# Half products of the next batch moved from ahead of the second pair of tiles to behind the pass over the values, in eight steps of a batch

### What does this kernel compute?

```python
def _L0_attn_ref(x, ln_g, ln_b, w_qkv, b_qkv, w_rel, w_out, b_out):
    ...
    xn = (x - mu) * jax.lax.rsqrt(var + LN_EPS) * ln_g + ln_b
    qkv = (xn @ w_qkv + b_qkv).reshape(b, t, 3, H, hd)
    ...
    scores = jnp.einsum('bhqd,bhkd->bhqk', q, k) * scale
    ...
    attn = jax.nn.softmax(scores + bias, axis=-1)
    out = jnp.einsum('bhqk,bhkd->bhqd', attn, v)
    out = jnp.transpose(out, (0, 2, 1, 3)).reshape(b, t, dim)
    return out @ w_out + b_out
...
def _reference_tuple_inner(x, W_r, W_k, W_v, mu_r, mu_k):
    ...
    r = jax.nn.sigmoid(jnp.einsum('btc,dc->btd', xr, W_r))
    k = jnp.einsum('btc,dc->btd', xk, W_k)
    k_act = jnp.square(jax.nn.relu(k))
    out = r * jnp.einsum('btc,dc->btd', k_act, W_v)
...
x = L0_attn_x
xn = _layernorm(x, axis=-1)
x = x + _L0_attn_ref(xn, ...) + _L0_ffn_ref(xn, ...)
```

### Which lines change?

Two kinds of entries in `PLAN` move. In steps 1, 3, 7, 8, 9, 11, 12 and 13 the half product goes from place 0 (behind the first pair) to place 1 (behind the second pair, and in the middle batches also behind `av`). The transposes `o1` and `o2`, which only the last batch runs, go from place 1 to place 2. The reads of `v.b` and `out.b` on ScalarE and VectorE move with them. Half products in steps 2, 4, 10 and 14 stay at place 0.

```diff
 PLAN = {
     0: [("xaT", "next"), None, None],
-    1: [("q.a", "next"), None, None],
+    1: [None, ("q.a", "next"), None],
     2: [("q.b", "next"), ("m1", "this"), None],
-    3: [("k.a", "next"), None, None],
+    3: [None, ("k.a", "next"), None],
     4: [("k.b", "next"), ("inv", "prev"), None],
     5: [("xnT", "next"), ("o0", "end"), None],
     6: [None, ("m2", "this"), None],
-    7: [("v.a", "next"), None, None],
-    8: [("v.b", "next"), None, None],
-    9: [("kf.a", "next"), ("o1", "end"), None],
+    7: [None, ("v.a", "next"), None],
+    8: [None, ("v.b", "next"), None],
+    9: [None, ("kf.a", "next"), ("o1", "end")],
     10: [("kf.b", "next"), ("m3", "this"), None],
-    11: [("out.a", "prev"), None, None],
-    12: [("out.b", "prev"), None, None],
-    13: [("r.a", "next"), ("o2", "end"), None],
+    11: [None, ("out.a", "prev"), None],
+    12: [None, ("out.b", "prev"), None],
+    13: [None, ("r.a", "next"), ("o2", "end")],
     14: [("r.b", "next"), ("m0", "next"), None],
     15: [("kv", "next"), None, None],
 }
```

### Where does the old version spend its time?

The page is one execution under the profiler, slowest core; times in us unless marked ns, Lnnn a source line. Parts: engine busy times, 40 slices in busy tenths (PEclk is TensorE's granted clock), DMA queues, the critical chain, the costliest instruction groups (busy, mean ns, idle before and its releaser), DMA issues.

```text
span 444.0 us, 9764 instructions
## 1 busy us (share of the span) xinstructions
PE 418.8 (94%) x2640; PEld 183.3 (41%) x2640; DVE 357.6 (81%) x694; ACT 329.8 (74%) x646; POOL 184.2 (41%) x315
## 2 busy tenths in 40 slices
PE   6889998999999999999999999999999999988895
PEld 4754332343444343443444343443445343433332
DVE  6779998788887888888887888888887887989811
ACT  2124876688788888788788887788788887878783
POOL 3584353544524571535424471535434471330100
PEclk9999999899999999999999999999999999999999
DMA  7576341113512242213511242214421242221000
GB/s 192 127 211 195 113 166 38 53 63 139 176 51 66 106 144 98 83 63 146 167 61 59 100 148 94 83 63 152 161 72 49 99 159 83 83 66 53 1 27 24
DMA packets 32864, 44.78 MB, mean 101 GB/s; under 512 B 5763, under 2 KB 13315, under 8 KB 32845
## 3 DMA queue, kind: packets, MB, share of 16 engines
q1 hardware_dynamic: 31925, 43.43, 30.3%
q10 hardware_dynamic: 920, 1.12, 1.0%
HBM read 20.12 MB, written 23.04 MB: 97 GB/s over the span
## 4 chain that ended last, share of the span: by engine, by line
PE 84%; DVE 6%; SPq 2%; DMA 2%; issue 2%; ACT 2%; ACTq 0%; DVEq 0%
PE max_ps L607 31%; PE av_ps L643 29%; PE sh_ps L541 8%; PE sc_ps L631 5%; PE sh_ps L548 5%; DVE maxima L905 5%; PE sh_ps L536 2%; PE sh_ps L584 2%; SPq L330 2%; DMA K<-scratch 1%; ACT probs L739 1%; PE max_ps L631 1%; PE av_ps L664 1%; DMA rel_sb<-rel_in 1%; DMA scratch<-parts_k 1%
## 5 line engine op out<-in xcount | busy, mean ns | idle before, releaser
L905 DVE TENSOR_REDUCE maxima<-max_ps 128x1 f32<-128x512 f32 x512 | 321.3, 684 | 57.4 <-PE max_ps L607 56.3
L739 ACT ACTIVATE probs<-sc_ps 128x512 f32<-128x512 f32 x500 | 271.2, 605 | 61.9 <-PE sc_ps L631 59.2
L607 PE MATMUL max_ps<-K,Q 48*128 48x512 f32 x512 | 194.3, 449 | 8.8 <-DVE maxima L905 7.1
L631 PE MATMUL sc_ps<-Q,K 50*128 50x512 f32 x500 | 188.7, 452 | 0.0
L607 PEld LDWEIGHTS max_ps<-K,Q 48*128 48x128 f32 x512 | 85.2, 184 | 135.3 <-DVE maxima L905 114.8
L643 PE MATMUL av_ps<-probs,V 128*32 128x512 f32 x1024 | 137.2, 608 | 1.7 <-ACT probs L739 1.6
L631 PEld LDWEIGHTS sc_ps<-Q,K 50*128 50x128 f32 x500 | 82.6, 184 | 4.3 <-ACT probs L739 0.8
L1068 POOL TENSOR_TENSOR V<-v_stage,row_sb 128x32 f32<-128x32 f32 x128 | 27.8, 252 | 65.5 <-PE av_ps L643 50.2
L643 PEld LDWEIGHTS av_ps<-probs,V 128*32 128x32 f32 x1024 | 20.4, 108 | 35.3 <-ACT probs L739 27.4
L1018 POOL TENSOR_SCALAR res<-res_next 128x512 f32<-128x512 f32 x8 | 4.9, 618 | 51.5 <-issue 51.5
L750 ACT COPY o_raw<-av_ps 128x512 f32<-128x512 f32 x31 | 18.2, 587 | 8.4 <-PE av_ps L643 4.7
(11 more groups left out here) (99 smaller groups left out, 373.6 us busy)
## 6 DMA issues: line engine op xcount, KB each, us to landing
o_scratch<-o_raw SPq DMA_DIRECT2D x28, 256.0 KB, 2.1
Q<-scratch SPq DMA_DIRECT2D x64, 96.0 KB
K<-scratch SPq DMA_DIRECT2D x62, 96.0 KB
scratch<-parts_q SPq DMA_DIRECT2D x7, 512.0 KB, 2.7
scratch<-parts_k SPq DMA_DIRECT2D x7, 512.0 KB, 2.7
scratch<-parts_q SPq DMA_DIRECT2D x7, 256.0 KB, 2.9
scratch<-parts_k SPq DMA_DIRECT2D x7, 256.0 KB, 3.0
oC<-o_scratch SPq DMA_DIRECT2D x7, 256.0 KB, 3.6
```

The costliest lines, as they stand in the source:

```text
L607: nc.tensor.matmul(max_ps[:, bank(tile), :], Q[part, head // 2, i * P:(i + 1) * P], K[part, head // 2, :], start=True, stop=True).then_inc ...
L631: nc.tensor.matmul(score_ps(tile, b), K[part, head // 2, kt * P:(kt + 1) * P], Q[part, head // 2, :], start=True, stop=True).then_inc(scor ...
L739: nc.scalar.activation(probs[:, (4 * s + i) % RING, :], score_ps(4 * s + i, b), ACT.Exp, scale=SCALE).then_inc(probs_ready, 1)
L905: nc.vector.tensor_reduce(maxima[:, g % 2, 0, hg % 2, 0, col:col + 1].bitcast(fp32), max_ps[:, bank(tile), :], AX.X, ALU.max, negate=True) ...
```

### What were the times without the change?

| | before |
|---|---|
| median of 3 runs | 447.07 us (444.06 to 448.24) |
| profiled execution, own time | 445.81 us |
| its span | 444.0 us |
| TensorE matmul busy | 418.8 us (94%) |
| VectorE busy | 357.6 us (81%) |
| ScalarE busy | 329.8 us (74%) |
| GpSimd busy | 184.2 us (41%) |
| chain that ended last, by engine | PE 84%; DVE 6%; SPq 2%; DMA 2%; issue 2%; ACT 2% |

### What did the forecast say?

TensorE's order was taken to bound the middle batches. Each move adds 0.63 us and gives back 0.25 us; 48 x 0.38 = 18 us slower gives 465 us, 8 times in 10 between 457 and 470 us.

### What happened to the run time?

New time over old: 1.0434, so slower.

The changed kernel took 466.92 us (median of 4 runs, 465.09 to 472.72), against 447.65 us before (4 runs): 1.0434 times as long, 95% interval 1.0367 to 1.05. The ratio compares fast runs alone; the run of 472.72 us had a mean granted clock of 0.982. The profiled execution took 465.09 us, with a span of 463.3 us against 444.0 us. Its mean granted clock was 1.000 against 0.996 before: before, the clock was lower for a few microseconds of the first batch (0.93 from 70 to 80 us, 0.74 from 80 to 84 us) and 1.00 in all six middle batches.

What follows compares the result with a forecast made beforehand.

Steps and rivals of the forecast that it cites:

- the same mechanism: Middle batches: a half product at place 0 fills most of a bank wait, behind the pass none; 0.38 us net a move.
- The price behind the pass over the values: At place 1 of middle batches, a half product covers no wait and adds its full 0.63 us.
- The price at place 0: From a step's third pair to the next step's second, a half product costs 1.53 - 1.28 = 0.25 us.
- The step that was too even: All six middle batches: TensorE's order bounds them, and each of 48 moves gives back the same 0.25 us.
- The smaller terms: Later reads may add a few tenths per batch; first and last batches change by about 1 us at most.
- The other side: Middle steps: banks return early, four pairs run unwaited, one switch saved; 0.08 us less a step, near 443 us; over 1% faster: 0.04.

### Why was the prediction right, and where one step was too even?

**The main cause.** The change made the kernel 4.3% slower because it moved half products out of a spot where TensorE would mostly have waited anyway, ahead of a tile whose bank of PSUM was not free yet, into one where it would not. Behind the pass over the values a half product costs its full 0.63 us. Ahead of the second pair, leaving it out shortened the time from one pass to the next by 0.00 to 0.45 us only. Eight moves add 8 x 0.63 = 5.04 us to a batch; the batch grew by 3.18 us, so 1.86 us came back, 0.23 us a move. Over six batches that is 19.06 of the 19.3 us of span. About 0.4 of the 3.18 us came by another path, a moved read on ScalarE, told below. The forecast was 465 us, by the same mechanism; the changed kernel took 466.92 us.

**The price behind the pass over the values** was forecast as the 0.63 us between the start of a half product and the next tile. It measured 0.64 us there in the changed kernel's timeline, and leaving six of the eight half products out of the changed kernel took 0.62 to 0.65 us from each of the six stretches, though the next stretch took one of these gains back. No dear change between kinds of product showed, nor a cheap one.

**The price at place 0** was forecast as 0.25 us, from one step that had no half product and waited 0.32 us for a bank. In the changed kernel the same wait of mostly 0.31 us stands in step after step: TensorE's idle time for VectorE's reductions rose from 7.1 us in 21 waits to 21.5 us in 64. The Trainium skill, "Perfetto Trace Analysis", section "Optimization Strategy", says that the same gap repeating on the engine that should be saturated can mean too few buffers for the next tile. The trace agrees, with three banks for the max tiles and 57 of these 64 waits between 0.28 and 0.32 us; no run had more banks.

**What shows that it is the bank.** With reductions and exponentials shortened to 128 of 512 columns in both kernels, so that banks come back early, leaving place 0 gave back 0.56, 0.65 and 0.65 us in three stretches where it had given 0.17, 0.45 and 0.27 us at full size. There the half product costs the same at both places, and the move costs nearly nothing. A stretch without any half product fell from 2.71 to 2.31 us by the shortening, one with a half product at place 0 stayed at 2.95 us. Both kinds of tiles were shortened at once; that the bank is VectorE's is read from the wait rows.

**The step that was too even.** The forecast let TensorE's order bound every step of a middle batch and took 0.25 us for every move. The mean was near (0.23 us), the single values were not: what the stretch lost by giving up its half product was 0.00 us ahead of step 1, 0.17 us ahead of step 3, 0.45 us ahead of step 7 and 0.27 us ahead of step 11. Moving only the first halves of q, k, the mix's key and its gate therefore cost 0.52 us a move, 460.58 us in all against 447 us before, and not the 456 us that the mean would give; and leaving six first halves out of the kernel before saved 0.13 us each, not 0.25 us.

**Where ScalarE ends the stretch.** In two places it is ScalarE, and not TensorE's order, that decides. Ahead of step 1 the pass over the values waits 0.17 to 0.22 us for ScalarE's exponentials in all six middle batches of the changed kernel, so nothing came back. Ahead of step 9 ScalarE's copy of the attention sums is held by the store of the sums before, its next exponentials come late, and TensorE waits for a score bank. In every kernel that copy started 7.7 to 8.3 us after the pass of step 6, and the pass of step 9 followed it at a fixed distance. So from the pass of step 6 to that of step 9 the kernel before took 9.66 us with the half products at place 0 of steps 7 and 9 and 9.67 us without them, and the mix's key gave nothing back when it left. Even with banks given back early and v back at place 0, the six other moves cost 1.21 us a batch, 0.80 us of it around that stretch, so the bank of the max tiles does not explain all of the moves alike.

**The smaller terms.** The later reads of v and of the output were put at a few tenths a batch. For v that holds: the pass of step 9 started 1.63 us after the copy of the sums where v was read ahead of that copy, and 2.12 us after it in the changed kernel, where the read stands behind the copy, 0.49 us later in each batch. From the pass of step 6 to that of step 9 a batch went from 9.66 to 10.03 us, and this read is what lengthened it: the distance from the copy grew by 0.49 us, while the copy itself came about 0.1 us earlier. The read came in place of the net price of the moves around it, which the wait for the store hid. For the output no such delay showed: the stretch with its moved read grew by 0.32 us, one with the same moves of products and no moved read by 0.38 us. First and last batch were put at 1 us at most: the last grew by 0.9 us; the first can't be read, as the granted clock of the kernel before was lower in a part of it (0.74 from 80 to 84 us).

**What was luck.** That the sum came within 2 us of the time is in part chance. In the changed kernel single moves gave back less than 0.25 us in some steps and more in others, and around step 9 a read on ScalarE stood in for moves that TensorE's order would have priced.

**The other side** of the forecast, four pairs running without a wait and a switch saved, would have needed VectorE to return banks sooner. In the changed kernel it ran dry for 0.86 us during the pass and the half product, and began 0.53 us after the run's first product; a bank took 1.28 us to come back, as before. No run shows the 0.35 us that this side put from the second pair to the next pass: it stayed at 0.43 us in the changed kernel.

What stays open is what a batch would take with that store out of the way; no run took it away, and none gave the max tiles a fourth bank.

### What carries over to other kernels?

A small product in a saturated engine's order is priced by what it stands in front of. Here it cost 0.00 to 0.45 of its 0.63 us ahead of a tile whose bank was not free yet, and all of its time behind a long product during which the banks were emptied. To cost a move, find the same stretch without the product in the trace, here one step of sixteen, and take the difference of starts; then look at several such stretches, as the wait that is covered can be another one in each. Where another engine ends the stretch, here ScalarE behind a store, the product's place decides nothing and that engine's own order does: a read of 0.49 us put behind the late copy cost all of it. Busy shares alone can't show it: TensorE was 94% busy before and 91% after, with the same work.

### What did the runs show of the hardware?

The granted clock fell in the middle of some executions. In the changed kernel with six first halves left out it fell in two of the six middle batches, each time behind two waits in a row; before the second fall TensorE waited 0.31 us for a max bank and 0.59 us for a score bank:

```profile
368.70 0.49 PE L608 MATMUL max_ps<-K,Q 48*128 48x512 f32 x1 [0.31 <-DVE maxima L906]
369.77 0.50 PE L632 MATMUL sc_ps<-Q,K 50*128 50x512 f32 x1 [0.59 <-ACT probs L740]
```

and the windows behind it (us, PE busy with instructions, granted clock, DMA share, GB/s) show the clock:

```profile
368.00:370.00 2.00, 1.10 (x6) 1.00 0.61 215
370.00:372.00 2.00, 2.00 (x11) 0.69 0.25 97
372.00:374.00 2.00, 2.00 (x8) 0.50 0.00 0
374.00:376.00 2.00, 2.00 (x8) 0.50 0.00 0
```

0.50 is the lower of the two levels, 1.2 GHz instead of 2.4 GHz. The Trainium skill, "TensorE: Matmul & The Clock Gate", Part 1, states just these two levels. The windows agree, with 1.00 and 0.50 where one level fills a window. The two batches took 52.53 and 56.01 us where their undisturbed neighbours took 49.8 us, so a fall cost 2.8 or 6.2 us, about as much as the change cost in a batch or twice that. The same two waits in a row stood in the other four middle batches too, the second a little shorter (0.45 to 0.55 us against 0.59 and 0.61 us), at a clock of 1.00. In the changed kernel with reductions and exponentials shortened to 128 of 512 columns, TensorE waited about 1.1 us for a score bank in each of two batches one behind the other, and the clock fell in the second only. So such a wait does not decide it alone, and what does is not shown. In the changed kernel the 64 waits for a max bank, mostly of 0.31 us and apart from each other, left the clock at 1.00 throughout the profiled execution.
